# Zeroing the message buffer and loading edge weights and lanes in the MLP stage of a graph network kernel

**Trace summary.** One profiled execution on the slowest core, in us unless ns is written; L12 is line 12 of the kernel. 1 busy time (PEld: TensorE's weight loads), 2 busy tenths in 40 slices (PEclk: granted clock), 3 DMA queues, 4 the chain that ended last, 5 costly groups with the idle time before them and its releaser, 6 DMA issues. The chain is left out here.

```text
span 22912.3 us, 403732 instructions
## 1 busy us (share of the span) xinstructions
PE 12585.9 (55%) x124898; PEld 9935.3 (43%) x124898; DVE 12120.2 (53%) x32784; ACT 3993.8 (17%) x10818; POOL 9314.4 (41%) x10721
## 2 busy tenths in 40 slices
PE   1000266666666655995797599579725555433433
PEld 1000144444444415884786488468713333322323
DVE  3053033333333373996699499669923333345858
ACT  0000011111111102221221222122102222211010
POOL 5677544444444401331332133123234444457171
PEclk9995555555555557996898799689956666655656
DMA  9976322121212325332432433253211111123434
GB/s 64 115 161 118 50 35 35 34 35 35 35 35 35 35 58 152 86 85 68 142 85 62 148 86 86 57 150 85 68 50 39 39 39 39 43 68 110 139 115 129
DMA packets 2307246, 1747.21 MB, mean 76 GB/s; under 512 B 744173, under 2 KB 2113541, under 8 KB 2305714
## 3 DMA queue, kind: packets, MB, share of 16 engines
q1 hardware_dynamic: 1558006, 941.51, 17.1%
q0 software_dynamic: 309216, 536.66, 11.8%
q10 hardware_dynamic: 439512, 262.80, 5.7%
HBM read 1108.68 MB, written 693.50 MB: 79 GB/s over the span
## 5 line engine op out<-in xcount | busy, mean ns | idle before, releaser
L591 POOL DMA_INDIRECT edges_rows<-raw,edges_perm_now x1824 | 1947.2, 1068 | 2781.3 <-DVEq L1162 2235.1
L591 POOL DMA_INDIRECT attend_rows<-key_rows,attend_fetch_now x1824 | 1769.8, 970 | 1048.0 <-POOL attend_fetch_now L1564 728.8
L1704 DVE TENSOR_SCALAR attend_hot<-iota,attend_sloc_now,attend_share 128x128 f32<-128x128 f32 x7296 | 1950.5, 380 | 3.8 <-PE attend_seg L1626 3.7
L591 POOL DMA_INDIRECT keys_rows<-table,keys_staged x1564 | 1683.7, 1077 | 546.1 <-issue 481.7
L1626 PE MATMUL attend_seg<-attend_rows,attend_hot 128*128 128x49 f32 x14592 | 1805.6, 277 | 10.9 <-DVE attend_hot L1704 7.8
L591 POOL DMA_INDIRECT mlp_xin<-table,mlp_staged x1564 | 1523.6, 974 | 499.1 <-issue 463.4
L1626 PEld LDWEIGHTS attend_seg<-attend_rows,attend_hot 128*128 128x128 f32 x14592 | 1715.8, 193 | 12.2 <-issue 12.2
L1607 PE MATMUL attend_top<-identb,attend_s_lo 128*128 128x128 bf16 x7296 | 1685.8, 315 | 0.0
L1607 PE MATMUL attend_top<-identb,attend_s_hi 128*128 128x128 bf16 x7296 | 1646.4, 309 | 3.5 <-issue 3.5
L1144 DVE TENSOR_SCALAR edges_oht<-edges_ps_b,edges_lane 128x512 fp8e4<-128x512 f32 x456 | 342.5, 751 | 2074.6 <-PE edges_ps_b L1037 1066.7
L597 POOL DMA_INDIRECT messages<-spread_out,spread_place_now x912 | 1200.8, 1317 | 394.5 <-issue 340.9
(11 more groups left out here) (511 smaller groups left out, 27612.7 us busy)
## 6 DMA issues: line engine op xcount, KB each, us to landing
key_rows<-expand_out ACTq DMA_DIRECT2D x304, 624.0 KB
attend_ea<-edge_attrs SPq DMA_DIRECT2D x912, 160.0 KB
tally_rows<-messages SPq DMA_DIRECT2D x152, 864.0 KB, 4.8
expand_oht<-dst_hots SPq DMA_DIRECT2D x304, 384.0 KB, 3.5
attend_oht<-src_hots SPq DMA_DIRECT2D x912, 128.0 KB
raw<-keys_rows ACTq DMA_DIRECT2D x46, 1445.0 KB
messages<-keys_zeros SPq DMA_DIRECT2D x171, 384.0 KB
spread_oht<-src_hots SPq DMA_DIRECT2D x152, 384.0 KB
```

Source lines behind the costliest of these rows:

```text
L591: return nc.gpsimd.indirect_dma_start(out=out, out_offset=None, in_=table, in_offset=bass.IndirectOffsetOnAxis(ap=index, axis=0))
L1704: ins = v.tensor_scalar(hot[three][:, u, c, :], k.iota[:], sloc_now[three][:, e:e + 1], share[three][:, u, c:c + 1], ALU.is_equal, ALU.mult)
```

**Old kernel.**

- median of 3 runs: 22942.77 us (22914.16 to 22945.28)
- profiled execution: 22914.16 us, its span 22912.3 us
- busy: TensorE matmul, VectorE, GpSimd, ScalarE: 55%, 53%, 41%, 17% of the span
- GpSimd gathers of the keys stage: 1564, first at 252.4 us, last at 2611.2 us
- GpSimd gathers of the MLP stage: 1564, first at 16941.2 us, last at 20145.0 us
- zeros to the messages: 171 transfers of 384 KB
- fill stores ahead of them: 92 transfers of 408 KB
- load of `k.w_a`, 912 KB, and of `k.dloc`, 456 KB: 4.5 and 5.4 us to landing

**Task.**

```python
edge_index = stack([src, dst])
# 1: gated messages with a distance cutoff, then 4 attention layers
x = _layernorm(x + _L0_gnn_ref(x, edge_index, edge_attr_40, edge_weight, ...))
# 2: a three-layer MLP on [x[src], x[dst], edge_feat] of every edge, mean over dst
x = _layernorm(x + _L1_gnn_ref(x, edge_index, edge_attr_16, W1, b1, W2, b2, W3, b3))
# 3: out = segment_sum(x[row] * (edge_weight / sqrt(deg[row] * deg[col]))[:, None], col)
x = _layernorm(x + _L2_gnn_ref(x, edge_index, edge_weight))
# 4: the same without weights, with self loops
x = _layernorm(x + _L3_gnn_ref(x, edge_index, 6250))
```

**Modification.** The zeroing of `k.msg` leaves the keys stage. In `mlp_pass` ScalarE issues it instead, ahead of its loop, in 8 transfers that read one zeroed tile `blank` with a stride of 0. The edge weights no longer have a buffer of their own: they are four extra columns of `k.ea`, whose row grows from 160 to 164 floats. `k.w_a` and `k.dloc` are loaded by ScalarE in `mlp_pass`, ahead of the zeros, straight from `k.ea` (pieces of 4 floats) and from `k.dloc_b` (pieces of 4 bf16 values). The lanes are no longer collected in the hots stage, and the two loads in `next_tables` are gone.

```diff
+EAROW = GR * RBF + GR
-ZW = 1536
-ZEROS = NS * GR * MSG // ZW
@@ edge_keys, sync
-            with sp.Fori(0, ZEROS) as n:
-                sp.dma_start(k.msg.rearrange("(p u) w -> p (u w)", p=P)[:, bass.ds(n * ZW, ZW)], zeros[:, 0:ZW // 2].bitcast(BF16)).then_inc(s_out, 16)
-            sp.wait_ge(s_out, 16 * (13 + 2 * CHUNKS + ZEROS))
+            sp.wait_ge(s_out, 16 * (13 + 2 * CHUNKS))
@@ edge_pass
-        attr = [ph.sb(f"attr{b}", [P, CHR, GR * RBF]) for b in two]
-        wt = [ph.sb(f"wt{b}", [P, COL]) for b in two]
+        attr = [ph.sb(f"attr{b}", [P, CHR, EAROW]) for b in two]
...
                     sp.dma_start(k.ea.rearrange("(u p) w -> p u w", p=P)[:, at, :], attr[p][:]).then_inc(s_kept[p], 16)
-                    sp.dma_start(k.weights[:, bass.ds(n * COL, COL)], wt[p][:]).then_inc(s_kept[p], 16)
...
-                    a(wt[p][:], rows[b][:, :, WT], ACT.Copy)
-                    a(attr[p][:].rearrange("p u (c w) -> p (u c) w", w=RBF), rows[b][:, :, 0:RBF], ACT.Copy).then_inc(s_attr, 1)
+                    a(attr[p][:, :, GR * RBF:], rows[b][:, :, WT].rearrange("p (u c) -> p u c", c=GR), ACT.Copy)
+                    a(attr[p][:, :, 0:GR * RBF].rearrange("p u (c w) -> p u c w", w=RBF),
+                      rows[b][:, :, 0:RBF].rearrange("p (u c) w -> p u c w", c=GR), ACT.Copy).then_inc(s_attr, 1)
@@ dst_hots, sync
-                    sp.dma_start(lanes[:, at, :], k.dloc_b.rearrange("(u p) c -> p u c", p=P)[:, at, :]).then_inc(s_lanes, 16)
-            sp.wait_ge(s_lanes, 32 * HALF)
-            sp.dma_start(k.lanes_d, lanes[:].rearrange("p u c -> p (u c)")).then_inc(s_listed, 16)
-            sp.wait_ge(s_listed, 16)
@@ attend, sync
-                        sp.dma_start(ea[b][:], k.ea.rearrange("(u p) w -> p u w", p=P)[:, at, :]).then_inc(s_load[b], 16)
+                        sp.dma_start(ea[b][:], k.ea.rearrange("(u p) w -> p u w", p=P)[:, at, 0:GR * RBF]).then_inc(s_load[b], 16)
@@ next_tables, sync
-            if stage == 1:
-                sp.dma_start(k.w_a[:], k.weights).then_inc(s_out, 16)
-                sp.dma_start(k.dloc[:], k.lanes_d).then_inc(s_out, 16)
-                sp.wait_ge(s_out, 32)
@@ mlp_pass
+        blank = ph.sb("blank", [P, GR * MSG], BF16)
@@ mlp_pass, scalar
+            act.dma_start(k.w_a[:].rearrange("p (u c) -> p u c", c=GR), k.ea.rearrange("(u p) w -> p u w", p=P)[:, :, GR * RBF:]).then_inc(s_extra, 16)
+            act.dma_start(k.dloc[:].rearrange("p (u c) -> p u c", c=GR), k.dloc_b.rearrange("(u p) c -> p u c", p=P)).then_inc(s_extra, 16)
+            act.wait_ge(s_blank, 1)
+            for u in range(0, NS, NS // 8):
+                act.dma_start(k.msg.rearrange("(p u) w -> p u w", p=P)[:, u:u + NS // 8, :], blank[:].unsqueeze(1).to_broadcast([P, NS // 8, GR * MSG])).then_inc(s_blanked, 16)
             act.sem_inc(s_1a, 2)
...
+            act.wait_ge(s_extra, 32)
+            act.wait_ge(s_blanked, 16 * 8)
@@ mlp_pass, vector
+            v.memset(blank[:], 0.0).then_inc(s_blank, 1)
@@ program
+        k.w_a, k.dloc = sb("w_a", [P, NS * GR]), sb("dloc", [P, NS * GR], BF16)
         next_tables(nc, k, 0, out, i)
         mlp_pass(nc, k, i)
         collect(nc, k, 0, k.sum, F, k.tail[:, 0:F], k.agg2, False, "collect_mlp")
-        k.w_a, k.dloc = sb("w_a", [P, NS * GR]), sb("dloc", [P, NS * GR], BF16)
```

More of the change, by code:

```diff
@@ L62 @@
 KROW = F + 4
+EAROW = GR * RBF + GR
 EX = 6
 MSG = 3 * F
-ZW = 1536
-ZEROS = NS * GR * MSG // ZW
-assert ZEROS * ZW == NS * GR * MSG and ZW // 2 <= C // 2 * F
 KDOT = F + 2
@@ L987, in _ @@
             for b in two:
-                sp.wait_ge(s_kept[b], 32 * (CHN // 2))
+                sp.wait_ge(s_kept[b], 16 * (CHN // 2))
                 sp.wait_ge(s_ohk[b], 16 * (CHN // 2))
@@ L1065, in step @@
                     act.wait_ge(s_rows[b], (thirds(s, t) + 1) * (16 * COL))
-                    after(act, s_kept[p], halves(s, t) * 32)
-                    a(wt[p][:], rows[b][:, :, WT], ACT.Copy)
-                    a(attr[p][:].rearrange("p u (c w) -> p (u c) w", w=RBF), rows[b][:, :, 0:RBF], ACT.Copy).then_inc(s_attr, 1)
+                    after(act, s_kept[p], halves(s, t) * 16)
+                    a(attr[p][:, :, GR * RBF:], rows[b][:, :, WT].rearrange("p (u c) -> p u c", c=GR), ACT.Copy)
+                    a(attr[p][:, :, 0:GR * RBF].rearrange("p u (c w) -> p u c w", w=RBF),
+                      rows[b][:, :, 0:RBF].rearrange("p (u c) w -> p u c w", c=GR), ACT.Copy).then_inc(s_attr, 1)
                     after(act, s_scat[p], halves(s, t) * (16 * CHR))
@@ L1191, in dst_hots @@
         s_row, s_kept = ([ph.sem(f"{n}{b}") for b in two] for n in ("s_row", "s_kept"))
-        lanes, s_lanes, s_listed = ph.sb("lanes", [P, NS, GR], BF16), ph.sem("s_lanes"), ph.sem("s_listed")
         block = ph.block()
@@ L2153, in mlp_pass @@
         s_w, s_init, s_staged, s_step, s_join, s_turn = (ph.sem(n) for n in ("s_w", "s_init", "s_staged", "s_step", "s_join", "s_turn"))
+        s_blank, s_blanked, s_extra = (ph.sem(n) for n in ("s_blank", "s_blanked", "s_extra"))
         s_rows, s_load, s_used, s_sums, s_stored = ([ph.sem(f"{n}{b}") for b in range(2)] for n in ("s_rows", "s_load", "s_used", "s_sums", "s_stored"))
@@ L2450, in program @@
     k.raw, k.raw_d, k.edges_d = dram("raw", [EP, REC]), dram("raw_d", [EP, REC_D]), dram("edges_d", [EP, EF])
-    k.ea, k.krow = dram("edge_attrs", [NS * P, GR * RBF]), dram("key_rows", [NS * P, GR * KROW])
+    k.ea, k.krow = dram("edge_attrs", [NS * P, EAROW]), dram("key_rows", [NS * P, GR * KROW])
     k.sloc_a, k.dloc_b = dram("src_lanes", [NS, W], BF16), dram("dst_lanes", [NS * P, GR], BF16)
@@ L2458, in program @@
     k.msg = dram("messages", [NS * P, GR * MSG], BF16)
-    k.weights, k.lanes_d = dram("edge_weights", [P, NS * GR]), dram("dst_lanes_by_lane", [P, NS * GR], BF16)
     k.neutral = dram("neutral", [1, F])
```

**Effect.** The kernel now needs 0.74% more time.

The changed kernel takes 23101.29 us (median of 5, 23055.55 to 23127.74) against 22942.77 us before: a ratio of 1.0074, with a 95% interval of 1.0056 to 1.0090. It is slower: by about 170 us by the ratio (129 to 206), by 159 us between the two medians. The profiled execution took 23101.95 us, its span is 23100.3 us, 188 us more than the span before.

The account below looks back on a forecast made before the run. ScalarE's queue, held ahead of the MLP loop with GpSimd only two chunks ahead, sets the added time: 150 + 150 + 260 = 560 us, less 51, less 30 given back, makes +479 us: 23,420 us, range 23,200 to 23,850.

Parts of the forecast that it names:

- The hold: MLP stage: ten transfers hold ScalarE's queue 560 us before its first activation; beyond the 51 us already waited, 509 us are added.
- The price of the small pieces: MLP stage: weight and lane loads, 58,368 pieces each at 267 per us, at most 219 us each; 150 us each taken.
- The price of the zeros: MLP stage: 67.2 MB of zeros hold ScalarE's queue for 184 to 682 us; 260 us taken.
- The credit in the keys stage: Keys stage: without zeroing beside them GpSimd's gathers take 1.27 us instead of 1.37; at most 50 us gained, 25 taken.
- The other side of the prediction: MLP stage: the ten issues don't hold ScalarE, transfers drain beneath the loop, only the keys stage changes: about 22,890 us; faster: 0.07.
- The wider rows: Edges stage: edge-weight stores taken as off the path; no cost stated for the wider attribute rows.

**Why the prediction was wrong.**

The prediction said slower, by the right mechanism, but at 23,420 us with a range from 23,200 us. The kernel took 23,101 us, below the range. The main cause of the outcome: ScalarE issues ten transfers ahead of its first activation, its queue is held until they have mostly drained, TensorE's first transposes wait for a signal that stands behind them in ScalarE's list, and GpSimd, only two chunks ahead, waits 194 us with them. The first activation moved from 50.5 to 259.9 us behind the stage's start, and the MLP stage grew from 3277.5 to 3460.9 us, by 183 us. With the same zeros issued by the same queue in 38 transfers, one behind each chunk of the loop, the kernel was level with the one before (1.0003, 0.9993 to 1.0012), and with twice the bytes ahead of the loop the first activation came another 206.6 us later.

**The hold exists and goes to the end: right.** The prediction said that ScalarE's queue stands while its transfers wait for room, and that this is added to the time. The queue was occupied from the first issue to the first activation without a gap. The Trainium skill says in "DMA: Bandwidth & Descriptors", under "Issuing engines are not separate DMA queues", that the sequencer time of an issue "is usually small relative to the DMA itself". The trace agrees for an issue with nothing large pending before it (0.40 us for 1.8 MB in the loop), and here it was not so: behind an undrained transfer an issue took as long as 8.4 MB need, 25.7 us.

**The price of the small pieces: this step failed.** The prediction took 150 us for the weight loads and 150 us for the lane loads, from SyncE's 749 us for 200,000 pieces in the keys stage. Those were DRAM to DRAM copies in pieces of 160 bytes, with gathers beside them. The two loads together, 116,736 pieces of 16 and 8 bytes, kept the DMA engines busy from 16943 to about 17025 us: some 80 us, or about 1,400 pieces per us instead of 390. That is 220 us of the roughly 320 us by which the forecast of +479 us overshot the +158 us between the medians, and by far the largest single miss. On their own, with the zeros elsewhere, the loads held the queue for 44 us, less than the 50 us for which ScalarE waits for the first gathers anyway.

**The price of the zeros: 54 us too high.** The prediction took 260 us for the 67.2 MB of zeros, between bounds of 184 and 682 us. They moved at 326 GB/s, 206 us. The old zeroing, 682 us for the same bytes, was no measure of what the engines can do. The Trainium skill, in "DMA: Bandwidth & Descriptors" under "Where 436 GB/s comes from", gives about 358 GB/s as the limit of one core on the HBM side. The zeros lie under it, but no run shows what sets their 326 GB/s, and the figure is no ceiling in this case: from 1102 to 1208 us, under the fill stores, the trace of the kernel before shows 370 GB/s.

**The last transfer doesn't hold the queue: left out.** An issue returns when the transfers ahead of it have made room, so the last 8.4 MB drained under the loop (from 17203 to 17230 us, behind the first activation, the DMA engines still moved 327 GB/s), and the hold was 259 us where the two loads and the zeros need about 286 us together. The prediction added up whole durations, and so counted 26 us too much.

**The head start: left out.** While ScalarE was held, GpSimd finished the second chunk. The second chunk's first activation came 47 us behind the first one's (17202.67 to 17249.66 us) and not 90 us (16986.95 to 17077.38 us). From the first to the last transposed chunk the stage was 26 us shorter than before (3201 against 3227 us), and 42 us shorter with twice the zeros (3185 us); without a long hold the same length lay between 3215 and 3244 us, so the gain is real but its size is not known to better than some 15 us.

**The credit in the keys stage: near in size by luck, wrong in its mechanism.** The prediction gave 25 us back because the gathers should run faster without zeros beside them. They didn't: 494 against 497 in the same 682 us, and the last one at 2609.0 against 2611.2 us. Yet moving only the zeros, from the keys stage into the MLP loop, gained 0.11% (0.02 to 0.21%), about 26 us, and with the wider rows on another chip the same move gained 41 us between the medians. Where it is gained is open: in the first pair of traces the edges stage was 70 us shorter (5516 against 5586 us), in the second pair only 5 us (5614 against 5619 us). The other side of the prediction, about 22,890 us if the transfers drain beneath the loop, would need 50 us less than before; with the zeros in the loop the whole change came out level with the kernel before.

**The wider rows: counted as free, and they aren't.** The prediction held that the stores of the edges stage lie off the path and counted nothing for rows of 656 bytes in place of 640. With the wide rows alone the kernel was 0.37% slower (0.23 to 0.51%), 97 us on that chip, and one trace of each shows most of it in the edges stage (5679 against 5586 us). In the comparison of the full change on the first chip that stage was only 26.5 us longer. Whether it is the odd row length, the changed copy on ScalarE or the missing store that shifts the loop was not tried.

So of the 188 us between the two profiled spans 183 us are the MLP stage, and what is left nearly cancels. The forecast for that stage was +509 us. The difference of 326 us is 220 us for the small pieces, 54 us for the zeros, 26 us for the last transfer and 26 us for the head start. The wide rows' cost and the zeros' gain are each known only to within some 30 us, and their sum differs between the chips: 71 us from the parts on one, 7 us for the kernel with both (and the two small loads) on the other.

**What to carry to other kernels.**

In these traces an engine that issues transfers also waits for them: a large transfer behind another large one holds the engine's instruction stream for the time its predecessor needs (25.7 us for 8.4 MB), so here bulk stores belong between pieces of work, a few at a time, and not ahead of a loop. The 67 MB of zeros, behind the two small loads, cost 183 us ahead of the loop, and in 38 portions inside it the kernel was level with the one before. A signal that frees another engine is held with everything else behind such transfers. The rate for the small pieces was taken from DRAM to DRAM copies of 160 bytes with gathers beside them, and it overstated the price more than three times; whether the direction, the size or the load made the difference was not tried.

**What the runs showed of the hardware that was not expected.**

- Pieces of 16 and 8 bytes from DRAM into SBUF went at about 1,400 per us (116,736 in some 80 us), while the DMA engines' records show a share of 1.6 to 1.7 at 32 to 43 GB/s.
- Writes of zeros from one SBUF tile read with a stride of 0 ran at 326 GB/s in rows of 1,152 bytes with nothing beside them; each transfer of 8.4 MB held the next issue for 25.7 us.
- The edges stage of one and the same kernel took 5404.5 us on one chip and 5586.4 us on another, in one trace each: 182 of the 197 us between their profiled spans, at the same granted clock of 0.50.
